# Causal attention: loop-free programs, and the query side's mask as matmuls of 64 rows

## The chip, the cores and the metric

The kernel runs on one core of a Trainium2 chip. The metric is the device time of one execution in microseconds (us). Five engines work side by side, each on its own list of instructions: TensorE (PE for its matmuls, PEld for its weight loads), VectorE (DVE), ScalarE (ACT), GpSimd (POOL) and SyncE (SP, which issues DMAs). They wait for each other through semaphores.

## The reference

Two transformer layers on x (2 x 1024 x 512), each an attention and a feed-forward part, all of them with a layernorm ahead of and behind them and a residual:

```
x = x + layernorm(attention0(layernorm(x)))     32 query heads, 8 key/value heads, width 16
x = x + layernorm(lora_experts(layernorm(x)))   dense 512x512 plus four experts of rank 8
x = x + layernorm(attention1(layernorm(x)))     32 query and 32 key/value heads, width 16
x = x + layernorm(gptq_swiglu(layernorm(x)))    4-bit weights, 512 -> 2 x 1376 -> 512

scores = einsum('bkgqd,bkmd->bkgqm', qg, k) / sqrt(16)
scores = where(tril(ones(s, s)), scores, -inf)  # s = 1024
out    = einsum('bkgqm,bkmd->bkgqd', softmax(scores), v)
```

The change lies in the attention, which both layers run through the same function.

## The kernel before

`attend` handles one layer in 16 units. A unit is four heads of one batch element, as two pairs; the two heads of a pair (e = 0 and 1) lie at partitions 0 to 63 and 64 to 127, so that their matmuls use the two halves of TensorE's rows. Values are float32; each head's q and k are stacked as three slots of 16, so a score has 48 rows to sum over.

A unit computes its scores twice. The *query side* (L696) has query rows on the partitions. It serves only to find each query's largest score: VectorE reads the scores from the PSUM bank and reduces them. The *key side* (L707) has key rows on the partitions. It has two more rows (50 in all), which subtract the maximum that the query side found, so ScalarE can apply exp directly (L802); GpSimd zeroes what lies above the diagonal (L654), and TensorE multiplies by v (L729, 17 columns of weights, one of them for the sum of the row). Later the output of a unit is turned (L737) and VectorE divides it by the sums (L875, L879).

Each side is cut into nine slots per pair (`QUERY_SLOTS`, `KEY_SLOTS`; an entry is a block of 128 rows and the range of columns it gets), so a unit has 18 queries and 18 keys. A slot fills one double bank, [128, 2, 512], with one or two pieces. A query piece that ends on its own block's diagonal needs the causal mask: five of the nine slots have such a piece, namely (3: 512 columns), (0: 128, and 2: 384), (1: 256, and 5: 256), (4: 128, and 6: 384) and (7: 512). VectorE masks such a piece as it reads it: for each of the two heads one instruction adds the tile `mask_q` to the scores, writes them back and keeps the largest (L845; the trace shows it as CUSTOM_DVE_ANT_0 with a read of the accumulator behind it). A piece without a diagonal is one plain maximum over both heads (L842). After a unit's last query, `split` turns its maxima into the key side's two rows (L858 to L867), which travel by DMA.

Order on TensorE: keys and queries alternate, and after every second key come the values of an earlier pair of keys, so a round is key, query, key, query, values. Queries run seven ahead of keys, and 25 queries stand ahead of the first key (`HEAD`). All entries share a ring of three double banks (`RING`): an entry waits until the one three places earlier has been read, a key by exp, a query by VectorE (`freed`).

The units 0, 1, 14 and 15 are straight code; units 2 to 13 are a hardware loop on every engine, with three units per pass and four passes (L627 SP, L661 POOL, L771 PE, L811 ACT, L892 DVE). Inside it the counts that are waited for come from registers.

`load_constants` builds the identity and `mask_q` on GpSimd at the start (L122 to L133).

Of the kernel before, what the change touches and what calls it, by code (L numbers as in the profile page):

```python
# [23 lines left out]
BF16 = mybir.dt.bfloat16  # L24
# [49 lines left out]
class Core:  # L74


    def __init__(self, nc, ctx, ins, out):
# [4 lines left out]
        self.mask_q = sb("mask_q", [P, 512], BF16)  # L82
# [22 lines left out]
def load_constants(k, w0):  # L105
# [4 lines left out]
    with ExitStack() as ctx:  # L110
# [12 lines left out]
        def _(pool):  # L123
            pool.memset(k.ident[:, :], 0.0).then_inc(filled, 1)
            pool.memset(k.mask_q[:, :], 0.0).then_inc(filled, 1)
            pool.memset(w0["bm"][:, :], 0.0).then_inc(filled, 1)
            pool.memset(k.half[:, :], -0.5)
            pool.wait_ge(filled, 3)
# [3 lines left out]
            pool.affine_select(out=k.mask_q[:, 512 - P:], in_=k.mask_q[:, 512 - P:], compare_op=ALU.is_ge, fill=MASKED, base=0,  # L132
                               pattern=[[-1, P]], channel_multiplier=1)  # L133
# [412 lines left out]
def attend(k, layer, kv_heads, scratch, units, stacks):  # L546
# [6 lines left out]
    with ExitStack() as ctx:  # L553
# [18 lines left out]
        q_scores_ready, scores_passed, q_used = sem("q_scores_ready"), sem("scores_passed"), sem("q_used")  # L572
# [27 lines left out]
        def _(sp):  # L600
# [26 lines left out]
            with sp.Fori(0, (UNITS - 4) // SETS) as three:  # L627
                for i in range(SETS):
                    load(three * SETS + SETS + i, i)
                    shift(three * SETS + 2 + i, (2 + i) % SETS)  # L630
# [5 lines left out]
        def _(pool):  # L636
# [24 lines left out]
            with pool.Fori(0, (UNITS - 4) // SETS) as three:  # L661
# [25 lines left out]
        def _(pe):  # L687
            def query(v, i, ahead, slot, turn, banks):
# [4 lines left out]
                for qt, a, b, at in placed(QUERY_SLOTS[s]):  # L693
                    for e in range(2):
                        rows = slice(e * HR, e * HR + SR)
                        mm = nc.tensor.matmul(banks[:, e, at:at + b - a], q_stack[slot][rows, p, qt * P:(qt + 1) * P],  # L696
                                              k_stack[slot][rows, p % KP, a:b], start=True, stop=True)
# [73 lines left out]
            with pe.Fori(0, (UNITS - 4) // SETS) as three:  # L771
# [14 lines left out]
        def _(act):  # L786
# [24 lines left out]
            with act.Fori(0, (UNITS - 4) // SETS) as three:  # L811
# [10 lines left out]
        def _(dve):  # L822
# [5 lines left out]
            def query(v, i, ahead, banks):  # L828
# [8 lines left out]
                dve.sem_inc(scores_passed, 1)  # L837
                for n, (qt, a, b, at) in enumerate(segs):
                    to = qt + (TPB // 2 if a else 0)
                    last = q_used if n + 1 == len(segs) else None  # L840
                    if b < (qt + 1) * P:
                        r = nc.vector.reduce_max(tile[:, 2 * p:2 * p + 2, to:to + 1], banks[:, :, at:at + b - a], AX.X)  # L842
                    else:
                        for e in range(2):
                            r = nc.vector.tensor_tensor_reduce(  # L845
                                out=banks[:, e, at:at + b - a], in0=banks[:, e, at:at + b - a], in1=k.mask_q[:, 512 - b + a:], scale=1.0, scalar=MASKED,
                                op0=ALU.add, op1=ALU.max, accum_out=tile[:, 2 * p + e, to:to + 1])
# [753 lines left out]
```

## Time and profile before

| what | us |
|---|---|
| median of three runs (2099.87 to 2100.52) | 2100.39 |
| the profiled execution | 2101.3 |
| its span | 2099.5 |
| attention of layer 0, from 120.40 to 632.00 | 511.60 |
| attention of layer 1, from 1007.00 to 1519.00 | 512.00 |

| engine | busy, us | share of the span |
|---|---|---|
| PE | 1811.6 | 86% |
| PEld | 819.9 | 39% |
| DVE | 1263.5 | 60% |
| ACT | 816.1 | 39% |
| POOL | 471.8 | 22% |

The mean granted clock of TensorE is 0.941 of its upper level. The shares are averages over stages that have nothing in common: in the feed-forward parts VectorE and ScalarE have little to do, while in the attention they and TensorE feed one another through three banks. So a share says little about what an edit to the attention is worth. That is read from the stretches of single units and from the waits of one round of keys and queries.

### The profile page before, as it was taken

To read this page: it belongs to the slowest core of one execution; us is meant where nothing else is said; L and a number is where in the kernel's file an instruction comes from. 1 tells how busy PE (TensorE), PEld (TensorE's weight loads), DVE (VectorE), ACT (ScalarE), POOL (GpSimd) and SP (SyncE) were. 2 spreads that over 40 slices of the span, in tenths; PEclk is the share of its full clock that TensorE was granted. 3 is DMA by queue.
4 is the path that set the end of the run, shared out by engine and by line. 5 is a ranking of instruction groups with operands and counts; after the bars stand their busy time and mean duration, and the time that the engine had idled before them with its cause. 6 is when DMAs were issued, how large, how long until landed. Compare 5 with 4: busy or idle time off the path is not lost. (4 is left out here: it accounts for less than half of the span.)

```text
span 2099.5 us, 31347 instructions
## 1 busy us (share of the span) xinstructions
PE 1811.6 (86%) x9072; PEld 819.9 (39%) x9072; DVE 1263.5 (60%) x3604; ACT 816.1 (39%) x1022; POOL 471.8 (22%) x847
## 2 busy tenths in 40 slices
PE   6958888888889897999688888888884999999998
PEld 3533333333334454444333333333342444444443
DVE  5588888787844554546788788878388321011111
ACT  2106666565674343110166565656732111111000
POOL 3312212211221212423022222212256320000000
PEclk9968999998999898999699999989997999999999
DMA  8441331331300000247024433433052210000000
GB/s 293 139 91 25 49 49 25 47 48 26 47 3 0 1 0 21 90 121 186 16 40 58 63 53 43 62 55 41 13 156 77 72 35 15 1 20 0 20 0 20
DMA packets 57848, 111.15 MB, mean 53 GB/s; under 512 B 19687, under 2 KB 20727, under 8 KB 57224
## 3 DMA queue, kind: packets, MB, share of 16 engines
q1 hardware_dynamic: 54104, 98.81, 22.9%
q0 software_dynamic: 2048, 9.51, 1.5%
q10 hardware_dynamic: 1584, 1.57, 0.2%
q8 instruction: 40, 0.66, 0.1%
q14 instruction: 72, 0.59, 0.1%
HBM read 77.36 MB, written 32.51 MB: 52 GB/s over the span
## 5 line engine op out<-in xcount | busy, mean ns | idle before, releaser
L802 ACT ACTIVATE att_probs<-banks 128x1024 f32<-128x1024 f32 x576 | 573.3, 1025 | 421.7 <-PE banks L707 420.5
L845 DVE CUSTOM_DVE_ANT_0 banks<-banks,mask_q 128x128 f32<-128x128 f32 (+3 forms) x1024 | 468.6, 527 | 29.8 <-PE banks L696 21.0
L696 PE MATMUL banks<-att_k_stack,att_q_stack 48*128 48x512 f32 (+3 forms) x1536 | 291.8, 419 | 105.8 <-ACT att_probs L802 65.2
L654 POOL TENSOR_SCALAR_AFFINE_SELECT att_probs<-att_probs 128x256 f32<-128x256 f32 x512 | 198.9, 406 | 789.4 <-ACT att_probs L802 782.3
L842 DVE TENSOR_REDUCE att_chunk_max<-banks 128x2 f32<-128x1024 f32 x256 | 312.2, 1225 | 85.1 <-PE banks L696 61.9
L707 PE MATMUL banks<-att_q_stack,att_k_stack 50*128 50x512 f32 (+3 forms) x1536 | 294.6, 427 | 74.0 <-DVE att_chunk_max L845 53.3
L729 PE MATMUL banks<-att_probs,att_v_unit 128*17 128x512 f32 (+3 forms) x3072 | 318.2, 511 | 6.4 <-POOL att_probs L654 2.6
L1456 PE MATMUL banks<-ffn_xT,w_gate_up 128*128 128x512 f32 (+1 forms) x704 | 305.8, 597 | 0.7 <-ACT ffn_xT L226 0.7
L707 PEld LDWEIGHTS banks<-att_q_stack,att_k_stack 50*128 50x128 f32 x1536 | 135.7, 196 | 351.7 <-DVE att_chunk_max L845 174.5
L696 PEld LDWEIGHTS banks<-att_k_stack,att_q_stack 48*128 48x128 f32 x1536 | 149.5, 203 | 193.5 <-ACT att_probs L802 108.1
L1456 PEld LDWEIGHTS banks<-ffn_xT,w_gate_up 128*128 128x128 f32 (+1 forms) x704 | 133.0, 189 | 172.4 <-issue 171.3
L431 PE MATMUL banks<-proj_xT,w_front 128*128 128x512 f32 x416 | 188.0, 606 | 5.8 <-ACT proj_xT L226 5.8
L1491 DVE TENSOR_TENSOR w_front<-banks,ffn_silu 128x512 f32<-128x512 f32 (+1 forms) x44 | 30.4, 692 | 248.6 <-PE banks L1456 246.1
L1470 PE MATMUL banks<-w_down,w_front 128*128 128x512 f32 (+1 forms) x352 | 152.0, 592 | 2.7 <-POOL w_down L1319 1.8
L845 DVE DVE_READ_ACCUMULATOR2_ANT att_chunk_max<- 128x1 f32 x1024 | 146.7, 143 | 0.0
L1046 PE MATMUL banks<-w_o,out_xT 128*128 128x512 f32 x256 | 120.7, 617 | 11.7 <-ACT out_xT L226 11.7
L943 POOL TENSOR_TENSOR ffn_tail_rstd<-ffn_tail_var,minus_half 128x1 f32<-128x1 f32 x32 | 23.5, 735 | 457.1 <-DVE ffn_tail_minus_mean L935 457.1
L1427 ACT ACTIVATE ffn_silu<-banks 128x512 f32<-128x512 f32 (+1 forms) x44 | 26.2, 596 | 247.5 <-PE banks L1456 247.5
L370 POOL TENSOR_TENSOR proj_straight<-proj_straight,proj_swapped 128x512 f32<-128x512 f32 x52 | 84.1, 1618 | 158.6 <-DVE proj_swapped L473 158.6
L431 PEld LDWEIGHTS banks<-proj_xT,w_front 128*128 128x128 f32 x416 | 79.4, 194 | 102.0 <-issue 98.0
L729 PEld LDWEIGHTS banks<-att_probs,att_v_unit 128*17 128x17 f32 x3072 | 62.4, 98 | 114.5 <-issue 91.6
L469 DVE TENSOR_TENSOR proj_straight<-banks,proj_cos 128x512 f32<-128x512 f32 x52 | 36.0, 692 | 114.5 <-PE banks L431 114.5
(119 smaller groups left out, 1415.1 us busy)
## 6 DMA issues: line engine op xcount, KB each, us to landing
att_q_stack<-q_parts SPq DMA_DIRECT2D x192, 128.0 KB, 4.5
q_parts<-proj_parts SPq DMA_DIRECT2D x32, 512.0 KB, 3.4
att_k_stack<-k_parts SPq DMA_DIRECT2D x96, 128.0 KB, 6.0
k_parts<-proj_parts SPq DMA_DIRECT2D x20, 512.0 KB, 2.8
att_k_stack<-k_parts SPq DMA_DIRECT2D x96, 64.0 KB, 4.1
gate_up_room<-in_qweight_gu SPq DMA_DIRECT2D x8, 688.0 KB, 5.4
x<-in_x SPq DMA_DIRECT2D x4, 1024.0 KB, 12.4
out<-x SPq DMA_DIRECT2D x16, 256.0 KB, 2.0
```

The lines of the kernel that those rows point to most:

```text
L370: pool.tensor_tensor(straight[i][:, :], straight[i][:, :], swapped[i][:, :], ALU.add).then_inc(rotated, 1)
L431: mm = nc.tensor.matmul(bank[:, :], wt[:, kt, col * P:(col + 1) * P], r["xT"][:, kt, :], start=(kt == 0), stop=(kt == KT - 1))
L654: pool.affine_select(out=block, in_=block, compare_op=ALU.is_ge, fill=0.0, base=0, pattern=[[0, 2], [1, P]], channel_multiplier=-1).then_i ...
L696: mm = nc.tensor.matmul(banks[:, e, at:at + b - a], q_stack[slot][rows, p, qt * P:(qt + 1) * P], k_stack[slot][rows, p % KP, a:b], start=T ...
L707: mm = nc.tensor.matmul(banks[:, e, at:at + b - a], k_stack[slot][rows, p % KP, kb * P:(kb + 1) * P], q_stack[slot][rows, p, a:b], start=T ...
L729: mm = nc.tensor.matmul(out_bank[h][32 * j:32 * j + VW, a - h * 512:b - h * 512], v_unit[slot][:, kb, j % GV, :], probs[(base + s) % PROB_ ...
L802: nc.scalar.activation(probs[(c * NS + s) % PROB_SETS][p][:, :, :], ring[(begin + pos) % RING][:, :, :], ACT.Exp, scale=1 / HD ** 0.5).the ...
L842: r = nc.vector.reduce_max(tile[:, 2 * p:2 * p + 2, to:to + 1], banks[:, :, at:at + b - a], AX.X)
L845: r = nc.vector.tensor_tensor_reduce(out=banks[:, e, at:at + b - a], in0=banks[:, e, at:at + b - a], in1=k.mask_q[:, 512 - b + a:], scale= ...
L1046: mm = nc.tensor.matmul(tail["banks"][t % tail["depth"]][:, :], r["xT"][:, kt, t * P:(t + 1) * P], w["o"][:, kt, :], start=(kt == 0), stop ...
L1456: mm = nc.tensor.matmul(bank[f % 2][0:ftile(f), :], wgu[:, kt, at + f * P:at + f * P + ftile(f)], r["xT"][:, kt, :], start=(kt == 0), stop ...
L1470: mm = nc.tensor.matmul(tail["banks"][t % tail["depth"]][:, :], hT[0:ftile(f), f, t * P:(t + 1) * P], wd[0:ftile(f), f, :], start=(f == 0) ...
```

## The change

Three things change, all of them in `attend` and in the constants it uses.

1. The five hardware loops become Python loops, so that every engine's program is straight code and each wait is for a constant.
2. On TensorE, each query piece with a diagonal gets four more matmuls behind its two: they add the mask to the scores in the bank. `mask_q` is now [128, 128]: each half of 64 rows holds MASKED above the diagonal. A new tile `pick` holds a shifted identity per half. The first two matmuls (128 columns) send mask rows 0 to 63 to query rows 0 to 63, the other two (64 columns) send them to query rows 64 to 127.
3. On VectorE every query is a plain maximum, one per piece; the slot with two pieces of 256 columns is one instruction.

```diff
-        self.mask_q = sb("mask_q", [P, 512], BF16)
+        self.pick = sb("pick", [P, HR + P], BF16)
+        self.mask_q = sb("mask_q", [P, P], BF16)
...
-            pool.wait_ge(filled, 3)
+            pool.wait_ge(filled, 4)
...
-            pool.affine_select(out=k.mask_q[:, 512 - P:], in_=k.mask_q[:, 512 - P:], compare_op=ALU.is_ge, fill=MASKED, base=0,
-                               pattern=[[-1, P]], channel_multiplier=1)
+            for n, at in enumerate((0, HR)):
+                half = slice(at, at + HR)
+                pool.wait_ge(filled, 5 + 2 * n)
+                pool.affine_select(out=k.pick[half, :], in_=k.pick[half, :], compare_op=ALU.not_equal, fill=1.0, base=HR,
+                                   pattern=[[-1, HR + P]], channel_multiplier=1).then_inc(filled, 1)
+                pool.affine_select(out=k.mask_q[half, :], in_=k.mask_q[half, :], compare_op=ALU.is_ge, fill=MASKED, base=0,
+                                   pattern=[[-1, P]], channel_multiplier=1).then_inc(filled, 1)
...
                 for qt, a, b, at in placed(QUERY_SLOTS[s]):
+                    diagonal = b == (qt + 1) * P
                     for e in range(2):
                         rows = slice(e * HR, e * HR + SR)
                         mm = nc.tensor.matmul(banks[:, e, at:at + b - a], q_stack[slot][rows, p, qt * P:(qt + 1) * P],
-                                              k_stack[slot][rows, p % KP, a:b], start=True, stop=True)
+                                              k_stack[slot][rows, p % KP, a:b], start=True, stop=not diagonal)
+                    if not diagonal:
+                        continue
+                    end = at + b - a
+                    for e in range(2):
+                        rows = slice(e * HR, (e + 1) * HR)
+                        nc.tensor.matmul(banks[:, e, end - P:end], k.pick[rows, HR:HR + P], k.mask_q[rows, :], start=False, stop=False)
+                    for e in range(2):
+                        rows = slice(e * HR, (e + 1) * HR)
+                        mm = nc.tensor.matmul(banks[:, e, end - HR:end], k.pick[rows, 0:P], k.mask_q[rows, 0:HR], start=False, stop=True)
...
-            with pe.Fori(0, (UNITS - 4) // SETS) as three:
+            for three in range((UNITS - 4) // SETS):
...
-                dve.sem_inc(scores_passed, 1)
-                for n, (qt, a, b, at) in enumerate(segs):
-                    to = qt + (TPB // 2 if a else 0)
-                    last = q_used if n + 1 == len(segs) else None
-                    if b < (qt + 1) * P:
+                if len(segs) == 2 and segs[1][3] == 256:
+                    at = [qt + (TPB // 2 if a else 0) for qt, a, _, _ in segs]
+                    nc.vector.reduce_max(tile[:, 2 * p:2 * p + 2, at[0]:at[1] + 1:at[1] - at[0]],
+                                         banks[:, :, :].rearrange("p e (n w) -> p e n w", n=2), AX.X).then_inc(q_used, 1)
+                else:
+                    for n, (qt, a, b, at) in enumerate(segs):
+                        to = qt + (TPB // 2 if a else 0)
                         r = nc.vector.reduce_max(tile[:, 2 * p:2 * p + 2, to:to + 1], banks[:, :, at:at + b - a], AX.X)
-                    else:
-                        for e in range(2):
-                            r = nc.vector.tensor_tensor_reduce(
-                                out=banks[:, e, at:at + b - a], in0=banks[:, e, at:at + b - a], in1=k.mask_q[:, 512 - b + a:], scale=1.0, scalar=MASKED,
-                                op0=ALU.add, op1=ALU.max, accum_out=tile[:, 2 * p + e, to:to + 1])
-                    if last is not None:
-                        r.then_inc(last, 1)
+                    r.then_inc(q_used, 1)
```

The loops of SP, POOL, ACT and DVE are changed as the one of PE that is shown.

How it moves instructions: the first place is TensorE in the first unit of layer 0, at a second query of a round, with two pieces of 256 columns, and the values behind it. `banks0` to `banks2` are the ring, `banks3` the output; L707 is a key, L696 a query, L729 values. Before:

```order
L707 MATMUL banks1<-att0_q_stack0,att0_k_stack0 128x512 x2
L696 MATMUL banks2<-att0_k_stack2,att0_q_stack2 128x256 x4
L729 MATMUL banks3<-att0_probs0_0,att0_v_unit0 17x512 x2
L729 MATMUL banks3<-att0_probs0_1,att0_v_unit0 17x512 x2
L707 MATMUL banks0<-att0_q_stack0,att0_k_stack0 128x512 x2
```

The same place after, where the key is L724, the query L704, the values L746, and L711 and L714 are the mask's matmuls:

```order
L724 MATMUL banks1<-att0_q_stack0,att0_k_stack0 128x512 x2
L704 MATMUL banks2<-att0_k_stack2,att0_q_stack2 128x256 x2
L711 MATMUL banks2<-mask_q,pick 128x128 x2
L714 MATMUL banks2<-mask_q,pick 128x64 x2
L704 MATMUL banks2<-att0_k_stack2,att0_q_stack2 128x256 x2
L711 MATMUL banks2<-mask_q,pick 128x128 x2
L714 MATMUL banks2<-mask_q,pick 128x64 x2
L746 MATMUL banks3<-att0_probs0_0,att0_v_unit0 17x512 x2
L746 MATMUL banks3<-att0_probs0_1,att0_v_unit0 17x512 x2
L724 MATMUL banks0<-att0_q_stack0,att0_k_stack0 128x512 x2
```

Eight matmuls have come in between the query and the values, four behind each piece; the order of keys, queries and values is the same.

The second place is VectorE at the end of the loop's body, where a masked pass over two pieces of 256 columns, two plain passes and a masked one follow each other. L892 is the loop itself, L832 the increment of a semaphore. Before:

```order
L845 ISA banks2,att0_chunk_max<-banks2,mask_q 128x256
L845 ISA att0_chunk_max 128x1
L832 ISA
L842 TENSOR_REDUCE att0_chunk_max<-banks1 128x2
L892 REGISTER_ALU
L892 COMPARE_AND_BRANCH
L842 TENSOR_REDUCE att0_chunk_max<-banks0 128x2
L845 ISA banks2,att0_chunk_max<-banks2,mask_q 128x128
L845 ISA att0_chunk_max 128x1
```

And after, where L856 is the maximum of two pieces at once and L861 the one of a piece:

```order
L856 TENSOR_REDUCE att0_chunk_max<-banks2 128x2x2
L861 TENSOR_REDUCE att0_chunk_max<-banks1 128x2
L861 TENSOR_REDUCE att0_chunk_max<-banks0 128x2
L861 TENSOR_REDUCE att0_chunk_max<-banks2 128x2 x2
L861 TENSOR_REDUCE att0_chunk_max<-banks1 128x2 x2
```

The branch is gone, and each masked pass, of two instructions with their reads per piece, has become one reduction per piece or one in all.

## Rows read from the trace of the kernel before

**Rows 1.** Busy time by stretches: stretch, length, PE, PEld, DVE, ACT, POOL, granted clock, DMA.
```profile
178.60:207.10 28.50, 24.78 (x208) 10.44 (x200) 26.12 (x79) 18.93 (x20) 6.46 (x17) 1.00 0.31 45
265.30:294.50 29.20, 24.63 (x208) 10.44 (x200) 26.17 (x78) 18.81 (x20) 6.46 (x17) 1.00 0.31 44
294.50:329.10 34.60, 28.34 (x208) 12.16 (x200) 26.19 (x78) 18.89 (x20) 6.46 (x17) 0.85 0.24 37
387.50:421.70 34.20, 28.11 (x208) 11.83 (x200) 26.07 (x78) 18.92 (x20) 6.46 (x17) 0.85 0.24 37
480.10:515.80 35.70, 29.53 (x208) 13.06 (x200) 26.27 (x79) 18.92 (x20) 6.46 (x17) 0.81 0.25 36
1178.70:1213.50 34.80, 28.01 (x207) 11.85 (x200) 25.96 (x78) 18.91 (x20) 6.80 (x17) 0.85 0.35 48
1271.90:1305.30 33.40, 26.98 (x208) 11.58 (x200) 25.97 (x79) 18.92 (x20) 6.79 (x17) 0.90 0.38 50
1363.70:1399.80 36.10, 29.38 (x207) 13.05 (x200) 26.10 (x78) 18.91 (x20) 6.80 (x17) 0.81 0.35 46
```

**Rows 2.** Timeline in the loop, 1185 to 1200: start, us, engine, line, operation [idle before].
```profile
1185.40 0.19 PEld L707 LDWEIGHTS banks<-att_q_stack,att_k_stack 50*128 50x128 f32 x2 [0.85 <-DVE att_chunk_max L845]
...
1186.04 2.00 ACT L802 ACTIVATE att_probs<-banks 128x1024 f32<-128x1024 f32 x2 [1.10 <-PE banks L707]
...
1187.12 0.19 PEld L696 LDWEIGHTS banks<-att_k_stack,att_q_stack 48*128 48x128 f32 x2 [0.46 <-ACT att_probs L802]
...
1187.55 0.13 PEld L729 LDWEIGHTS banks<-att_probs,att_v_unit 128*17 128x17 f32 x8 [0.24 <-issue]
...
1187.83 1.22 DVE L842 TENSOR_REDUCE att_chunk_max<-banks 128x2 f32<-128x1024 f32 x1
...
1188.53 0.19 PEld L707 LDWEIGHTS banks<-att_q_stack,att_k_stack 50*128 50x128 f32 x2 [0.85 <-issue]
...
1189.11 0.19 PEld L707 LDWEIGHTS banks<-att_q_stack,att_k_stack 50*128 50x128 f32 x2 [0.28 <-DVE att_chunk_max L842]
...
1192.68 1.23 DVE L842 TENSOR_REDUCE att_chunk_max<-banks 128x2 f32<-128x1024 f32 x1 [3.63 <-issue]
```

**Rows 3.** Timeline of a round in straight code, 188.2 to 191.5.
```profile
188.30 0.19 PEld L707 LDWEIGHTS banks<-att_q_stack,att_k_stack 50*128 50x128 f32 x2 [0.85 <-DVE att_chunk_max L845]
...
188.41 0.19 PEld L696 LDWEIGHTS banks<-att_k_stack,att_q_stack 48*128 48x128 f32 x2
188.64 0.40 PE L696 MATMUL banks<-att_k_stack,att_q_stack 48*128 48x512 f32 x2
...
188.85 1.94 ACT L802 ACTIVATE att_probs<-banks 128x1024 f32<-128x1024 f32 x2 [0.84 <-PE banks L707]
...
189.92 0.30 PEld L696 LDWEIGHTS banks<-att_k_stack,att_q_stack 48*128 48x128 f32 x4 [0.69 <-ACT att_probs L802]
...
190.41 0.13 PEld L729 LDWEIGHTS banks<-att_probs,att_v_unit 128*17 128x17 f32 x8 [0.19 <-issue]
```

**Rows 4.** Timeline where a unit's last query is followed by the next unit.
```profile
205.72 0.19 PEld L696 LDWEIGHTS banks<-att_k_stack,att_q_stack 48*128 48x128 f32 x2 [0.70 <-ACT att_probs L802]
...
207.14 0.19 PEld L707 LDWEIGHTS banks<-att_q_stack,att_k_stack 50*128 50x128 f32 x2 [0.21 <-issue]
...
207.54 0.70 DVE L845 CUSTOM_DVE_ANT_0 banks<-banks,mask_q 128x512 f32<-128x512 f32 x1 [0.17 <-DVE att_max_turned L867]
...
209.00 0.50 PE L707 MATMUL banks<-att_q_stack,att_k_stack 50*128 50x512 f32 x2 [1.13 <-DVE att_chunk_max L845]
```

**Rows 5.** Busy time of the first unit's opening queries, columns as in rows 1.
```profile
123.97:147.44 23.47, 13.83 (x44) 5.96 (x44) 23.41 (x74) 0.00 (x0) 0.00 (x0) 0.50 0.36 50
```

**Rows 6.** Timeline of VectorE there: six plain maxima in a row.
```profile
137.91 6.89 DVE L842 TENSOR_REDUCE att_chunk_max<-banks 128x2 f32<-128x1024 f32 x6
```

**Rows 7.** Timeline of TensorE where the first key enters.
```profile
155.85 0.80 PE L707 MATMUL banks<-att_q_stack,att_k_stack 50*128 50x512 f32 x2 [0.74 <-DVE att_chunk_max L845]
```

**Rows 8.** Timeline of GpSimd at the start: the last constant.
```profile
2.44 0.29 POOL L132 TENSOR_SCALAR_AFFINE_SELECT mask_q<-mask_q 128x128 bf16<-128x128 bf16 x1
```

More of the change, by code:

```diff
@@ L124, in _ @@
             pool.memset(k.ident[:, :], 0.0).then_inc(filled, 1)
+            pool.memset(k.pick[:, :], 0.0).then_inc(filled, 1)
             pool.memset(k.mask_q[:, :], 0.0).then_inc(filled, 1)
@@ L571, in attend @@
         k_scores_ready, exp_done, pv_done = sem("k_scores_ready"), sem("exp_done"), sem("pv_done")
-        q_scores_ready, scores_passed, q_used = sem("q_scores_ready"), sem("scores_passed"), sem("q_used")
+        q_scores_ready, max_done, q_used = sem("q_scores_ready"), sem("max_done"), sem("q_used")
         split_chain, max_ready, shift_stored = sem("split_chain"), sem("max_ready"), sem("shift_stored")
@@ L626, in _ @@
             shift(1, 1)
-            with sp.Fori(0, (UNITS - 4) // SETS) as three:
+            for three in range((UNITS - 4) // SETS):
                 for i in range(SETS):
@@ L660, in _ @@
             stage(2, 2)
-            with pool.Fori(0, (UNITS - 4) // SETS) as three:
+            for three in range((UNITS - 4) // SETS):
                 for i in range(SETS):
@@ L770, in _ @@
             period(1, NORMAL, FIRST, start_of(1), 1, 0)
-            with pe.Fori(0, (UNITS - 4) // SETS) as three:
+            for three in range((UNITS - 4) // SETS):
                 for c in range(2, SETS + 2):
@@ L810, in _ @@
             act_unit(1, NORMAL, start_of(1), 1)
-            with act.Fori(0, (UNITS - 4) // SETS) as three:
+            for three in range((UNITS - 4) // SETS):
                 for c in range(2, SETS + 2):
@@ L891, in _ @@
             dve_unit(1, NORMAL, start_of(1))
-            with dve.Fori(0, (UNITS - 4) // SETS) as three:
+            for three in range((UNITS - 4) // SETS):
                 for c in range(2, SETS + 2):
```

## The prediction, made before the changed kernel had run

> **What bounds the kernel now.** I read the busy time by stretches first, cut where one unit's maxima end and the next begin. A unit that runs in straight code takes 28.5 us, one inside the hardware loop 29.2, and a unit that crosses the loop's back edge 33.4 to 36.1, with the granted clock at 0.81 to 0.90 [rows 1]. VectorE and TensorE look about equally full (26.1 and 24.8 of 28.5), so shares decide nothing, and I followed the waits along one round of two keys and two queries. In the loop a key's weights go in at 1185.40, its exp starts at 1186.04, the second query enters at 1187.12, values at 1187.55 and the next key at 1188.53 [rows 2]. A round is 0.64 + 1.08 + 0.43 + 0.98 = 3.13; nine of them and the turn of the output make the unit. The reader is to see that VectorE is not on this ring: the second query waits for the bank that the first key's exp empties (three entries earlier in the ring of banks), values stand behind that query on TensorE, and the next key behind values. The first query of a round has room, since the exp ends only some 1.7 after the key. In straight code the same ring reads 188.30, 188.85, 189.92, 190.41 [rows 3]: from key to exp it is 0.55 and no longer 0.64, because the wait there is for a constant and not for a register; a round is 3.04.
>
> VectorE is late at one place. After a unit's last query it works out the unit's maxima, so the next query, in at 205.72, is only taken up at 207.54, and the key that needs that query's bank enters at 209.00, 1.86 after the key before it at 207.14, with 1.13 of waiting for VectorE [rows 4]; elsewhere key follows key by 0.58 (1188.53 to 1189.11) [rows 2].
>
> **The change part by part.** The sum is made against the profiled execution, 2101.3 with a span of 2099.5, 0.9 above the median of 2100.4.
>
> *Straight programs.* Each layer has 12 units in the loop and three back edges. The six stretches with an edge take 34.6, 34.2, 35.7, 34.8, 33.4 and 36.1, which is 33.6 over six units of 29.2 [rows 1]. At the edge VectorE sits 3.63 without a releaser [rows 2], and TensorE behind it falls towards the lower clock. Without a branch nothing else is late there. The other part is 29.2 to 28.5 for 24 units, 16.8. Together -50.4. The two first and the two last units are straight already and gain nothing.
>
> *Masks on TensorE.* Each diagonal piece gets two pairs of bf16 matmuls (128 columns, then 64), one of a pair in each row group. Ten of a unit's 18 queries have a diagonal, but only the second query of a round is on the ring: five of the ten, two with one diagonal piece and three with two. Prices: a pair of weight loads holds the weights for 0.11 (188.30 to 188.41), and from key to query it is 0.34 (to 188.64), so a 512-column pair of streams takes 0.23, one of 128 columns 0.06, one of 64 0.03 [rows 3]. One piece: the second mask's load begins when the first mask starts, so 0.11 + 0.03 = 0.14. Two pieces of 128 and 384: now 0.11 + 0.11 + 0.17 = 0.39 (the trace has 0.49 from 189.92 to values at 190.41; the other 0.10 is the step to values); afterwards 0.11 four times (the first load and the three pairs before the wide piece), 0.17, 0.11 and 0.03, together 0.75, so 0.36 more. A unit pays 2 x 0.14 + 3 x 0.36 = 1.36. Fourteen units a layer pay it and the next-to-last pays 0.50: 2 x (14 x 1.36 + 0.50) = +39.1.
> No bf16 matmul is in this trace. Below, the loads vanish and only streams remain: 0.09 and 0.18, 0.72 a unit, +20.7. A gain is excluded, as the streams stand between query and values on the ring. Above, the two row groups go one after the other: 0.36 and 0.80, 3.12 a unit, +89.7. I take the middle one: the nearest rows are pairs of 48 rows, which load together in 0.11.
>
> *Query passes on VectorE.* A masked pass (two instructions and two readings) becomes one or two plain reduces. Along most of the ring this hides behind the exp and buys nothing. At the unit boundary it buys: pass and hop to the key are 1.46 for a masked one (207.54 to 209.00) and 1.28 for a plain one (1187.83 to 1189.11) [rows 2, 4], and two of them, the unit's last and the next unit's first, stand ahead of the late key: 0.36. The key then comes 1.50 after the one before it, and its query 1.61, where the ring asks for 1.62 (188.30 to 189.92) [rows 3], so all of it counts: 28 boundaries, -10.1. Bounds: nothing, or 0.45 each with the key's own stream, -12.6.
>
> *The opening queries.* Before the first key 18 queries keep VectorE busy for 23.41 of 23.47 us, at a clock of 0.50. Eight are plain at 1.15 (6.89 for six), so the ten masked ones take 14.2; as reduces they need 11.5 and, as an estimate, 0.1 for each of four second instructions: 2.3 less. Five more masked queries stand ahead of the first key at 155.85, which waits for VectorE: 1.2 less [rows 5 to 7]. Together 3.5 a layer, -7.0; bounds nothing (at half the clock TensorE's masks cost double and may show) and -8.1.
>
> *Constants.* GpSimd has five selects in a chain where there were two, at 0.29 each [rows 8], and the loads of the first stage stand behind them: 0 to 1.4, taken as +0.7.
>
> Sum: -50.4 + 39.1 - 10.1 - 7.0 + 0.7 = -27.7. From the median 2100.4 that is 2072.7, forecast 2073.
>
> Where values follow a query, with tiles of another shape, the step is 0.43 (1187.12 to 1187.55) and not the 0.34 from key to query [rows 2, 3]: a change of shape costs 0.09. The Trainium skill, "TensorEngine Tiling (Array Packing)", section Key Properties, has a change of tiling mode drain the engine, and the 0.09 agrees. By its wording 48 and 64 rows are the same mode, so nothing would drain; if row count or type matters as well, it is the second rival below.
> The Trainium skill, "TensorE: Matmul & The Clock Gate", section Weight-path perf modes, has weights of 128 columns that are not FP32 loaded faster, about twice as fast by its measurement. No row here shows it; by that rule the time would be near the first rival.
>
> **The rivals.**
> 1. *Cheap masks*: the bf16 loads hide almost wholly. One piece 0.09, two pieces 0.21 (the query's own second load still shows a little), 0.81 a unit, +23.3, sum -43.5: 2057. For: half the bytes per weight. Against: every 128-column load here holds 0.11.
> 2. *A drain at each change between query and mask*: 0.09 more for one piece (the way out is already paid at values), 0.27 for two; 2.35 a unit, +67.5, sum +0.7: 2101. For: the 0.09 at values. Against: keys of 50 and queries of 48 rows follow each other without it.
> 3. *Row groups one after the other* (slower): 3.12 a unit on the ring, +89.7, sum +22.9: 2123. It decides from 2.3 a unit, where it eats the 66.8 that the other parts give. For: most of the added matmuls are too short to cover each other's loads. Against: the two matmuls of a pair take one stream's time now.
> 4. *Straight code stalls too*: if the wait at the edge is for code, 18 more units of code have to arrive, and if as much waiting comes back elsewhere the 33.6 are lost: 2106. Against: the straight units of this trace run at 28.5 without such a wait.
>
> **How the numbers follow.** Forecast 0.48 (its own range 2062 to 2084: opening queries and boundary at their bounds, masks a fifth off), cheap masks 0.29, drain 0.09, one after the other 0.06, stalls 0.06, something unnamed 0.02. The range starts at the lowest masks with the best bounds, -50.4 + 20.7 - 12.6 - 8.1 = -50.4, so 2050, and reaches up to the drain, 2102: 0.85 of the chance. A measurement of this kernel can tell about 0.2%, 4.2 us, from no change. Faster by more than that: the first two cases and a little of the third, 0.79. Within it: most of the drain case, 0.08. Slower: the rest, 0.13.
>
> **What will show it.** Units of one length, a granted clock of 1.00 through the layer's middle and no idle VectorE without a releaser: the straight code is right. Rounds of 3.04 with a plain second query, 3.18 with one piece and 3.40 with two: the masks are sized right. A key 1.5 after the key before it at the boundary: VectorE's part is right. The prediction is wrong if rounds with two pieces pass 3.6 (drain, or one after the other) or stay under 3.3 (cheap), if a masked first query lengthens its round as well (then the ring is not what I read), or if TensorE or VectorE stops without a releaser inside units.

## The result and the profile after

The changed kernel takes 2048.0 us (median of four, 2046.35 to 2049.53) where the kernel before takes 2100.4. The ratio is 0.9751, 95% interval 0.9734 to 0.9768. The forecast was 2073 with a range of 2050 to 2102: the sign is right, the gain of 52.4 is nearly twice the 27.7 forecast, and the time lies just outside the range. The profiled execution took 2047.0, its span is 2045.3.

The busy time of single units after, columns as in [rows 1]:

```profile
288.10:316.92 28.82, 25.50 (x268) 12.13 (x264) 23.70 (x29) 18.66 (x21) 6.49 (x17) 1.00 0.31 44
...
1113.11:1141.93 28.82, 25.50 (x268) 12.13 (x264) 23.70 (x28) 18.66 (x21) 6.83 (x17) 1.00 0.44 58
```

The units behind a layer's first are alike now (28.81 to 28.85), and the granted clock is at its upper level in them. Of the two lengths in [rows 1], 29.2 in the loop and 28.5 in straight code, and the six stretches of 33 to 36, one length is left, 28.82. By the forecast it would have been 29.5: 28.5, plus 1.36 for the masks, less 0.36 at the unit boundary.

The timeline of the changed kernel at a unit boundary, which answers to [rows 3, 4]: L724 is a key, L704 a query, L711 and L714 the mask, L746 values, L861 the plain maximum.

```profile
173.09 0.18 PEld L724 LDWEIGHTS banks<-att_q_stack,att_k_stack 50*128 50x128 f32 x2 [0.21 <-issue]
...
173.09 3.74 DVE L861 TENSOR_REDUCE att_chunk_max<-banks 128x2 f32<-128x1024 f32 x4
...
174.37 0.19 PEld L724 LDWEIGHTS banks<-att_q_stack,att_k_stack 50*128 50x128 f32 x2 [0.58 <-DVE att_chunk_max L861]
...
174.71 0.19 PEld L704 LDWEIGHTS banks<-att_k_stack,att_q_stack 48*128 48x128 f32 x2 [0.15 <-ACT att_probs L819]
...
174.87 0.10 PEld L711 LDWEIGHTS banks<-mask_q,pick 64*128 64x128 bf16 x2
...
174.89 0.10 PEld L714 LDWEIGHTS banks<-mask_q,pick 64*128 64x128 bf16 x2
...
174.95 0.19 PEld L704 LDWEIGHTS banks<-att_k_stack,att_q_stack 48*128 48x128 f32 x2
...
175.43 0.13 PEld L746 LDWEIGHTS banks<-att_probs,att_v_unit 128*17 128x17 f32 x8
...
176.41 0.19 PEld L724 LDWEIGHTS banks<-att_q_stack,att_k_stack 50*128 50x128 f32 x2 [0.85 <-issue]
```

Two readings. The masked second query of two pieces takes 0.72 from its entry to values (174.71 to 175.43), where it took 0.49 before [rows 3]: 0.23 and not the forecast 0.36. The next load begins 0.02 after a mask's load (174.87 to 174.89), not 0.11. And the late key comes 1.28 after the one before it (173.09 to 174.37), where it was 1.86 [rows 4] and 1.50 was forecast; the query behind it is released by exp, 1.62 after the first key. The late key still waits for VectorE (0.58), but the ring no longer does.

A one-piece query, timeline of the same kernel, takes 0.53 to values (0.43 unmasked, [rows 2]): 0.10, forecast 0.14. Elsewhere in the trace it is 0.54, so 0.11.

```profile
200.41 0.19 PEld L704 LDWEIGHTS banks<-att_k_stack,att_q_stack 48*128 48x128 f32 x2 [0.78 <-ACT att_probs L819]
200.75 0.10 PEld L711 LDWEIGHTS banks<-mask_q,pick 64*128 64x128 bf16 x2 [0.16 <-issue]
...
200.94 0.13 PEld L746 LDWEIGHTS banks<-att_probs,att_v_unit 128*17 128x17 f32 x8
```

The slot with two pieces of 256 columns takes 0.71 (from 293.39 to 294.10) where it takes 0.43 without masks (317.06 to 317.49 in the kernel no_mask below): 0.28. A unit has two masked second queries at 0.11, two at 0.23 and one at 0.28, together 0.96. From key to key, rounds of the unit at 288 are 3.03 with a plain second query, 3.14 to 3.15 with one masked piece and 3.32 to 3.33 with two; the forecast was 3.04, 3.18 and 3.40.

### The profile page after: what moved, and what is told of

Its sections match the earlier page's. It is cut to its first block and busy times, and to the rows that moved or that the text cites. A ratio compares the mean times of both kernels' runs of the same rounds, so it can differ in the third digit from the quotient of the medians.

```text
span 2045.3 us, 30020 instructions
## 1 busy us (share of the span) xinstructions
PE 1817.9 (89%) x11120; PEld 866.5 (42%) x11120; DVE 1185.0 (58%) x2004; ACT 810.8 (40%) x1022; POOL 474.1 (23%) x851
## 3 DMA queue, kind: packets, MB, share of 16 engines
q8 instruction: 83, 1.36, 0.3%
## 5 line engine op out<-in xcount | busy, mean ns | idle before, releaser
L861 DVE TENSOR_REDUCE att_chunk_max<-banks 128x2 f32<-128x1024 f32 (+2 forms) x640 | 626.5, 1008 | 125.0 <-PE banks L714 74.4
L704 PE MATMUL banks<-att_k_stack,att_q_stack 48*128 48x512 f32 (+3 forms) x1536 | 318.7, 425 | 102.6 <-ACT att_probs L819 84.4
L746 PE MATMUL banks<-att_probs,att_v_unit 128*17 128x512 f32 (+3 forms) x3072 | 305.3, 492 | 7.5 <-ACT att_probs L819 3.4
L724 PE MATMUL banks<-att_q_stack,att_k_stack 50*128 50x512 f32 (+3 forms) x1536 | 279.2, 405 | 16.1 <-DVE att_chunk_max L861 13.1
L704 PEld LDWEIGHTS banks<-att_k_stack,att_q_stack 48*128 48x128 f32 x1536 | 154.1, 197 | 180.2 <-ACT att_probs L819 144.9
L724 PEld LDWEIGHTS banks<-att_q_stack,att_k_stack 50*128 50x128 f32 x1536 | 129.7, 187 | 233.7 <-issue 102.2
L438 PE MATMUL banks<-proj_xT,w_front 128*128 128x512 f32 x416 | 188.2, 606 | 5.8 <-ACT proj_xT L233 5.8
L711 PE MATMUL banks<-mask_q,pick 64*128 64x128 bf16 x1024 | 124.2, 239 | 0.0
L412 ACT ACTIVATE units<-banks 128x128 f32<-128x128 f32 (+3 forms) x32 | 14.1, 440 | 229.1 <-PE banks L451 224.6
L1483 PEld LDWEIGHTS banks<-w_down,w_front 128*128 128x128 f32 (+1 forms) x352 | 67.1, 192 | 87.2 <-issue 85.5
L966 ACT ACTIVATE ffn_tail_rows<-banks,ffn_tail_shift,ffn_tail_rstd 128x512 f32<-128x512 f32 x32 | 24.9, 778 | 196.9 <-POOL ffn_tail_shift L958 196.9
```

What stands on the lines that cost most here:

```text
L438: mm = nc.tensor.matmul(bank[:, :], wt[:, kt, col * P:(col + 1) * P], r["xT"][:, kt, :], start=(kt == 0), stop=(kt == KT - 1))
L711: nc.tensor.matmul(banks[:, e, end - P:end], k.pick[rows, HR:HR + P], k.mask_q[rows, :], start=False, stop=False)
L724: mm = nc.tensor.matmul(banks[:, e, at:at + b - a], k_stack[slot][rows, p % KP, kb * P:(kb + 1) * P], q_stack[slot][rows, p, a:b], start=T ...
L746: mm = nc.tensor.matmul(out_bank[h][32 * j:32 * j + VW, a - h * 512:b - h * 512], v_unit[slot][:, kb, j % GV, :], probs[(base + s) % PROB_ ...
L1483: mm = nc.tensor.matmul(tail["banks"][t % tail["depth"]][:, :], hT[0:ftile(f), f, t * P:(t + 1) * P], wd[0:ftile(f), f, :], start=(f == 0) ...
```

## The experiments

Each change below is made to the changed kernel unless it says otherwise. The kernel before had medians of 2101.3, 2101.9 and 2103.9 beside the three groups of runs; ratios are against these. Single executions of one changed kernel lie 2 to 12 apart, those of the kernel before 10 to 23, so a difference of a few us between two of these kernels is not to be read closely.

### Straight code alone

The five loops unrolled in the kernel before, VectorE still masking.

```diff
-            with pe.Fori(0, (UNITS - 4) // SETS) as three:
+            for three in range((UNITS - 4) // SETS):
```

> Only the five loops are unrolled; VectorE still masks. Theory (the loops were priced rightly, the masks too dear and VectorE's relief too cheap): the 33.6 of the back edges and the 16.8 of the loop units go and nothing else, 2100 - 50 = 2050, units of 28.5 throughout. Rival (straight code is worth more than forecast, because the first unit and the layer's tail also waited for the loop): 2030, and the rest of the change then costs 18.

Measured: 2051.2, ratio 0.9747 (0.9687 to 0.9808). The theory's 2050 holds, the rival's 2030 does not. A unit by its busy times:

```profile
323.25:351.72 28.47, 24.75 (x204) 10.43 (x200) 26.12 (x79) 18.92 (x20) 6.49 (x17) 1.00 0.31 45
```

### Without the masks, and with both kinds

> The changed kernel without the matmuls that add the mask: the maxima are taken over unmasked scores. Theory: what the mask matmuls cost on the ring is 1.0 us a unit (two rounds at 0.10, two at 0.29, one at 0.23), 28 units, so 2048 - 29 = 2019, every round of two plain queries 3.04. Rival (the mask matmuls hide, VectorE now sets the round): 2040 or more. By the prediction's 1.36 a unit it would be 2009.

> The changed kernel with VectorE's old masked passes kept, so that TensorE's masks are paid without their relief. Theory: straight code 2050 plus masks 29 = 2079 or a little more, the relief being worth 31 (0.62 for each of 28 units, 13 in the two openings and first units). The prediction's 17 for the relief gives 2065. Rival (straight code worth 70, relief as forecast): 2065 as well, told apart by straight_only.

In no_mask the four matmuls of each masked piece are gone; both_masks has VectorE's pass of the kernel before, with a wide tile of its own for it:

```diff
-                        nc.tensor.matmul(banks[:, e, end - P:end], k.pick[rows, HR:HR + P], k.mask_q[rows, :], start=False, stop=False)
...
-                        mm = nc.tensor.matmul(banks[:, e, end - HR:end], k.pick[rows, 0:P], k.mask_q[rows, 0:HR], start=False, stop=True)
```

```diff
-                if len(segs) == 2 and segs[1][3] == 256:
...
+                    if b < (qt + 1) * P:
                         r = nc.vector.reduce_max(tile[:, 2 * p:2 * p + 2, to:to + 1], banks[:, :, at:at + b - a], AX.X)
-                    r.then_inc(q_used, 1)
+                    else:
+                        for e in range(2):
+                            r = nc.vector.tensor_tensor_reduce(
+                                out=banks[:, e, at:at + b - a], in0=banks[:, e, at:at + b - a], in1=k.mask_v[:, 512 - b + a:], scale=1.0, scalar=MASKED,
+                                op0=ALU.add, op1=ALU.max, accum_out=tile[:, 2 * p + e, to:to + 1])
...
```

Measured: no_mask 2023.7, ratio 0.9610 (0.9550 to 0.9670); both_masks 2070.7, ratio 0.9845 (0.9783 to 0.9907). A unit of no_mask:

```profile
312.02:339.86 27.84, 23.16 (x204) 10.35 (x200) 23.78 (x29) 18.63 (x21) 6.46 (x17) 1.00 0.33 46
```

And of both_masks, with its first unit ahead of it:

```profile
155.84:178.96 23.12, 20.36 (x156) 10.02 (x156) 17.50 (x43) 12.34 (x13) 6.47 (x17) 0.67 0.01 1
...
324.58:353.70 29.12, 26.03 (x274) 12.14 (x264) 26.27 (x78) 18.69 (x20) 6.46 (x17) 1.00 0.31 44
```

With straight_only and the changed kernel this is a square of four unit lengths: 28.47 with neither, 29.12 with the masks alone, 27.84 with plain maxima alone, 28.82 with both. The masks cost 0.65 where VectorE is slow and 0.98 where it isn't. Most of the difference lies in two rounds, taken from key to key. In the round at the unit boundary the late key waits for VectorE's old passes anyway, and the masks add 0.07 there (3.56 to 3.63); beside plain maxima they add 0.25 (3.08 to 3.33). In the round with the output's turn, which carries no mask, they come with 0.10 less beside the old passes (3.58 to 3.48); why was not looked at. The plain maxima give 0.30 beside masks, all of it at the boundary, and 0.63 without them: 0.48 at the boundary (3.56 to 3.08) and 0.11 in the round with the output's turn (3.58 to 3.47).

In times: masks 19.5 (2051.2 to 2070.7) and plain maxima -22.7 (2070.7 to 2048.0); in the other order plain maxima -27.5 (2051.2 to 2023.7) and masks 24.3 (2023.7 to 2048.0). no_mask lies 5 above its theory's 2019, and its rival, that VectorE would set the round, falls. both_masks lies 8 below its theory's 2079 and 6 above the 2065 of the prediction's smaller relief: the theory's relief of 31 was too large.

### The masks in float32

```diff
-        self.pick = sb("pick", [P, HR + P], BF16)
-        self.mask_q = sb("mask_q", [P, P], BF16)
+        self.pick = sb("pick", [P, HR + P], F32R)
+        self.mask_q = sb("mask_q", [P, P], F32R)
```

> The changed kernel with the two tiles of the mask's matmuls in float32 (as the scores are) and not bf16. Theory (a mask's loads are short because the weights have two bytes): a mask load then holds as long as a score's, 0.11 from one to the next, the price goes from 0.96 a unit to the forecast 1.36, 2048 + 11 = 2059. Rival (the loads hide behind the streams whatever the type): 2048, masked rounds unchanged at 3.14 and 3.33.

Measured: 2065.8, ratio 0.9817 (0.9771 to 0.9864), units of 29.25. The rival falls. The theory holds for the unit (0.43 more); the time lies 7 above its 2059, in good part since the stretch of each layer's first unit is longer too (29.2 between its first two sets of maxima, 27.1 and 26.7 in the changed kernel). The timeline of its weight loads at a two-piece query (L710 the query, L717 and L720 the mask, L752 values):

```profile
176.34 0.18 PEld L710 LDWEIGHTS banks<-att_k_stack,att_q_stack 48*128 48x128 f32 x2
176.45 0.19 PEld L717 LDWEIGHTS banks<-mask_q,pick 64*128 64x128 f32 x2
176.56 0.19 PEld L720 LDWEIGHTS banks<-mask_q,pick 64*128 64x128 f32 x2
176.67 0.19 PEld L710 LDWEIGHTS banks<-att_k_stack,att_q_stack 48*128 48x128 f32 x2
176.78 0.19 PEld L717 LDWEIGHTS banks<-mask_q,pick 64*128 64x128 f32 x2
176.96 0.19 PEld L720 LDWEIGHTS banks<-mask_q,pick 64*128 64x128 f32 x2
177.19 0.13 PEld L752 LDWEIGHTS banks<-att_probs,att_v_unit 128*17 128x17 f32 x8
```

Load follows load by 0.11 until the wide piece streams, as the forecast had it, and the query takes 0.85 to values: 0.36 over the 0.49 of [rows 3], the forecast to the hundredth. The unit is 1.41 longer than without masks (29.25 against 27.84; forecast 1.36). The run changes the streamed mask together with the weights; that the loads make the difference is read from their distance, 0.11 here and 0.02 in bf16. In the grouped rows of the two kernels a mask's load is half as long in bf16. The changed kernel:

```profile
L714 PEld LDWEIGHTS banks<-mask_q,pick 64*128 64x128 bf16 x412 | 20.8, 98 | 0.0
L711 PEld LDWEIGHTS banks<-mask_q,pick 64*128 64x128 bf16 x412 | 20.0, 94 | 20.6 <-issue 12.2
```

The one in float32:

```profile
L717 PEld LDWEIGHTS banks<-mask_q,pick 64*128 64x128 f32 x414 | 39.5, 187 | 2.3
```

The Trainium skill, "TensorE: Matmul & The Clock Gate", section Weight-path perf modes, has weights of 128 columns that are not FP32 load about twice as fast; 94 to 98 ns against 187 agree.

### One matmul of 128 rows per head

```diff
...
-                        nc.tensor.matmul(banks[:, e, end - P:end], k.pick[rows, HR:HR + P], k.mask_q[rows, :], start=False, stop=False)
-                    for e in range(2):
-                        rows = slice(e * HR, (e + 1) * HR)
-                        mm = nc.tensor.matmul(banks[:, e, end - HR:end], k.pick[rows, 0:P], k.mask_q[rows, 0:HR], start=False, stop=True)
+                        mm = nc.tensor.matmul(banks[:, e, end - P:end], k.pick[:, :], k.mask_q[:, :], start=False, stop=True)
```

> The changed kernel with one matmul of 128 rows and 128 columns per head instead of two of 64 rows. Theory (a change of the tile's shape costs 0.09, as where values follow a query, so the 64 rows are what makes the masks cheap): one more change per masked piece and two where scores follow, 0.09 for one piece and 0.27 for two, 1.0 a unit, 2048 + 28 = 2076. Rival (half as many loads, shape is of no matter): 2040 to 2048.

Measured: 2091.2, ratio 0.9949 (0.9931 to 0.9966), units of 30.11. The rival falls: half the matmuls cost more than twice as much (2.27 a unit over no_mask, against 0.98). The theory has the sign and not the size: 43 above the changed kernel where it had 28. The timeline at a two-piece query (L703 the query, L709 the mask, L741 values):

```profile
207.71 0.19 PEld L703 LDWEIGHTS banks<-att_k_stack,att_q_stack 48*128 48x128 f32 x2 [0.17 <-ACT att_probs L814]
...
207.97 0.11 PEld L709 LDWEIGHTS banks<-mask_q,pick 128*128 128x128 bf16 x2
...
208.19 0.19 PEld L703 LDWEIGHTS banks<-att_k_stack,att_q_stack 48*128 48x128 f32 x2
...
208.78 0.13 PEld L741 LDWEIGHTS banks<-att_probs,att_v_unit 128*17 128x17 f32 x8
```

It takes 1.07 to values, 0.35 more than with 64 rows, where the theory had 0.27. The query behind a mask of 128 rows starts 0.22 after it (207.97 to 208.19), the one behind two masks of 64 rows 0.06 after the second (174.89 to 174.95). The prediction's second rival, a drain between query and mask, is thereby absent for 64 rows beside 48. For 128 rows there is such a stop on both sides of the mask; whether it is the drain was not told apart from another cause, that each head's mask now takes all rows, so that the two heads' masks can't run side by side.

### The loops kept, with and without the masks

The changed kernel with its five loops restored, and the same without the mask's matmuls, so that its maxima are taken over unmasked scores.

```diff
-            for three in range((UNITS - 4) // SETS):
+            with pe.Fori(0, (UNITS - 4) // SETS) as three:
```

> Masks and plain maxima as in the changed kernel, the five hardware loops as before. Theory: the parts add, so it lies 50 above the changed kernel: 2098, with back edges of 5 each. Rival (VectorE's old passes, which had to catch up behind the edge, are part of what an edge costs): edges of 3 or less, 2086 or below.

> The kernel with masks and plain maxima inside the hardware loops, without the mask's matmuls (maxima over unmasked scores). Theory (TensorE's longer loop body is what makes its back edges 6 to 12 us and not 5): edges fall to the 5 of the kernel before, units to 28.7, 2119 - 28 - 20 = 2071. Rival (the edges grew because VectorE's program changed): they stay at 6 to 12, 2091.

Measured: loops_kept 2119.5, ratio 1.0074 (1.0044 to 1.0104), 0.7% slower than before; loops_no_mask 2043.8, ratio 0.9715 (0.9690 to 0.9740). Both theories miss, the first by 22 and the second by 27, and both rivals fall; what the second names as the cause holds, but the edges fall to nothing and not to 5. Busy times of loops_kept, three units with a back edge behind one without:

```profile
259.84:289.79 29.95, 25.89 (x276) 12.25 (x268) 23.77 (x28) 18.81 (x21) 6.49 (x17) 1.00 0.27 43
289.79:328.76 38.97, 32.28 (x266) 15.00 (x260) 23.80 (x28) 18.59 (x20) 6.49 (x17) 0.78 0.15 34
...
487.65:529.75 42.10, 35.23 (x268) 16.63 (x264) 23.89 (x28) 18.72 (x21) 6.49 (x17) 0.72 0.17 32
1189.71:1226.07 36.36, 29.72 (x268) 13.94 (x264) 23.77 (x29) 18.74 (x21) 6.83 (x17) 0.86 0.36 47
```

Of loops_no_mask, the second with a back edge:

```profile
257.51:286.50 28.99, 23.67 (x212) 10.43 (x204) 23.90 (x28) 18.91 (x21) 6.46 (x17) 1.00 0.32 44
286.50:314.97 28.47, 22.98 (x201) 10.26 (x196) 23.80 (x28) 18.38 (x21) 6.46 (x17) 1.00 0.30 45
```

There the edge costs nothing at all, though the loop is still there: the six units with an edge take 28.47 to 28.75, as the others do. In the kernel before VectorE stood 3.63 at the edge without a releaser [rows 2]; the profile has 78 of its instructions a unit there, and with 28 that wait is gone. In loops_kept it is TensorE that stands so, before its next key, and VectorE waits for it (timeline):

```profile
298.95 0.13 PEld L746 LDWEIGHTS banks<-att_probs,att_v_unit 128*17 128x17 f32 x8 [0.25 <-issue]
...
303.31 0.79 PE L724 MATMUL banks<-att_q_stack,att_k_stack 50*128 50x512 f32 x2 [3.30 <-issue]
...
304.56 1.23 DVE L861 TENSOR_REDUCE att_chunk_max<-banks 128x2 f32<-128x1024 f32 x1 [4.27 <-PE banks L704]
```

The two kernels differ in the mask's matmuls alone, so these bring the wait: 201 to 212 matmuls a unit without it, 266 to 276 with it. The Trainium skill, "Runtime: NRT & Kernel Launch", section Instruction fetch mechanics, has a taken branch wait for its code when the target has left a small window of it; a wait that comes and goes with one engine's program agrees. That the length is what counts was not varied by itself.

So in this kernel straight code has no price of its own: it gives 49 beside VectorE's masks (2100.4 to 2051.2), 20 beside plain maxima without masks (2043.8 to 2023.7), and 72 in the changed kernel (2119.5 to 2048.0).

### Masked queries first

A table of 18 entries sets the order of a unit's queries; all nine first queries of the rounds are masked, and one second query of one piece.

```diff
-                s, p = divmod(i, PAIRS)
+                s, p = QUERY_ORDER[i]
```

> The changed kernel with a unit's queries in another order: all nine first queries of the rounds are masked ones, of the second queries only one (a single piece). Theory (only the second query of a round is on the ring): four of the five masked second queries leave the ring, 0.86 of 0.96 a unit, 28 units: 2048 - 24 = 2024. Rival (a mask costs its time wherever it stands, since TensorE is full): 2048.

Measured: 2031.2, ratio 0.9652 (0.9607 to 0.9698): 16.8 below the changed kernel, faster than both. Its weight loads in a round whose first query has two masked pieces (L726 key, L706 query, L713 mask, L748 values):

```profile
317.80 0.19 PEld L726 LDWEIGHTS banks<-att_q_stack,att_k_stack 50*128 50x128 f32 x2 [0.85 <-DVE att_chunk_max L863]
...
318.21 0.10 PEld L713 LDWEIGHTS banks<-mask_q,pick 64*128 64x128 bf16 x2
...
319.43 0.19 PEld L706 LDWEIGHTS banks<-att_k_stack,att_q_stack 48*128 48x128 f32 x2 [0.59 <-ACT att_probs L821]
...
319.86 0.13 PEld L748 LDWEIGHTS banks<-att_probs,att_v_unit 128*17 128x17 f32 x8 [0.24 <-issue]
...
320.84 0.19 PEld L726 LDWEIGHTS banks<-att_q_stack,att_k_stack 50*128 50x128 f32 x2 [0.85 <-DVE att_chunk_max L863]
```

The round is 3.04, the straight ring of [rows 3], with two masked pieces in it: there a masked first query is free, and the rival falls. The unit is 28.2 and not the expected 28.0. The boundary is not the cause: the late key comes 1.39 after the one before it, but that round is 3.03, from 314.77 to the 317.80 above. The difference is in the round with the output's turn (L756):

```profile
333.00 0.30 PEld L726 LDWEIGHTS banks<-att_q_stack,att_k_stack 50*128 50x128 f32 x4 [0.21 <-issue]
333.22 0.19 PEld L706 LDWEIGHTS banks<-att_k_stack,att_q_stack 48*128 48x128 f32 x2
...
333.95 0.86 PEld L756 LDWEIGHTS banks<-ident,att_out_and_sums 128*128 128x128 f32 x8
...
336.93 0.30 PEld L726 LDWEIGHTS banks<-att_q_stack,att_k_stack 50*128 50x128 f32 x4 [0.85 <-DVE units L894]
```

It takes 3.93, where the changed kernel takes 3.47 (307.50 to 310.97). Here the turn stands behind the first query, and with two masked pieces it begins 0.73 after that query and not 0.44 (307.73 to 308.17). The one masked second query is in this round too. So a masked first query is free in the other eight rounds, and not in this one.

### Values at another place

To shorten the ring itself, values were moved ahead of the second query (values_first, and with the reordered queries reorder_values_first), and between first query and second key (mid_values, with the reordered queries; mid_values4 takes the values of two rounds before).

```diff
...
+                    if after == "k" and kind == "q":
+                        old_values()
                     freed(pe, v, order, before, pos)
```

In the mid_values kernels the line ahead is another, so that values come before every second key; mid_values4 also sets `VALUES_AFTER` to 4 and shifts the copies of the output by a round:

```diff
+                    if kind == "k" and done % PAIRS == 0:
...
+                            values(v, done // PAIRS, c % SETS, c * NS)
...
                     freed(pe, v, order, before, pos)
```

> The changed kernel with the values of a round ahead of its second query on TensorE, not behind it. Theory (the ring is key, exp, second query, values, key): values now fill the time in which the second query waits for exp, the next key follows the second query, the ring shrinks from 3.04 to about 2.25, and VectorE's two passes (2 x 1.23, 1.37 with two pieces) set the round: units of about 25.8, 2048 - 84 = 1964. Rival (GpSimd's masks and the exp of the round before hold the values up): units of 28 or more, 2025 and up.

> Both: the masked queries first and the values ahead of the second query. Theory (with values moved VectorE sets the round, so the place of the masks no longer matters): within 6 of values_first, 1960. Rival (TensorE is now full and each mask costs its time): the same as values_first as well, but with rounds longer than VectorE's passes, 2.5 and more with no idle TensorE.

> The reordered queries, and the values of a round between its first query and its second key. Theory (values_first lost because the second key waits for the maxima of the query just ahead of the first key, 1.5, with values behind it; here values fill that wait): the second key comes 1.7 after the first, VectorE's passes of 1.23 set the round, 2.5 to 2.6, units of 25.6, 2031 - 73 = 1958. Rival (values now come too soon for the exp and GpSimd's zeros of the round before, and hold the second key up): units of 27.5 or more, 2011 and up.

> As mid_values, and the values are those of two rounds before and not of one. Theory: nothing that values need is late any more; if mid_values shows the rival's wait, this takes it away, units of 25.6, 1958; if it doesn't, the two are alike within 5. Rival (exp then waits for the third buffer of probabilities): slower than mid_values.

Measured: 2123.0, ratio 1.0092 (1.0063 to 1.0122); 2095.4, ratio 0.9964 (0.9945 to 0.9983); 2170.0, ratio 1.0322 (1.0297 to 1.0347); 2093.4, ratio 0.9959 (0.9941 to 0.9976). All four theories miss by 130 and more. The rival of values_first has the time (2025 and up) with another reason than the timeline shows, and the rival of mid_values4 falls. The timeline of values_first:

```profile
335.56 0.13 PEld L746 LDWEIGHTS banks<-att_probs,att_v_unit 128*17 128x17 f32 x8 [0.24 <-issue]
...
336.55 0.18 PEld L704 LDWEIGHTS banks<-att_k_stack,att_q_stack 48*128 48x128 f32 x2 [0.85 <-issue]
...
337.15 0.19 PEld L724 LDWEIGHTS banks<-att_q_stack,att_k_stack 50*128 50x128 f32 x2
...
337.38 2.36 DVE L862 TENSOR_REDUCE att_chunk_max<-banks 128x4 f32<-128x1024 f32 x2 [1.10 <-PE banks L714]
...
338.66 0.19 PEld L724 LDWEIGHTS banks<-att_q_stack,att_k_stack 50*128 50x128 f32 x2 [0.64 <-DVE att_chunk_max L862]
```

The second query now comes late, at 336.55; VectorE is idle 1.10 for it, and the second key at 338.66, three entries behind that query, waits for its maximum with values queued behind it: 3.5 a round. Values between first query and second key only swap the two queries' parts, as the timeline of mid_values4 shows:

```profile
300.86 0.19 PEld L706 LDWEIGHTS banks<-att_k_stack,att_q_stack 48*128 48x128 f32 x2 [0.96 <-ACT att_probs L819]
...
301.58 0.13 PEld L748 LDWEIGHTS banks<-att_probs,att_v_unit 128*17 128x17 f32 x8
...
304.18 0.19 PEld L706 LDWEIGHTS banks<-att_k_stack,att_q_stack 48*128 48x128 f32 x2 [0.96 <-ACT att_probs L819]
```

The first query now waits for the exp of the key three entries ahead of it, values stand behind it, and the masked queries are on this ring again: 3.32 a round. In mid_values a unit takes 31.64 and in mid_values4 30.39, so values of the round just before are also late there, as the rival said; that is 35 of the 77 between them. Most of the rest lies behind each layer's last maxima, where values in mid_values wait 0.88 for an exp (618.02) and the granted clock is 0.59 from 620 to 645; it was not taken apart further. With three banks each query waits for an exp and each key for a maximum; no place tried was better for the values than behind the second query.

## Why the prediction was off

**The ring: right.** Rounds with a plain second query are 3.03 to 3.04, masked first queries lengthen no round of the changed kernel, and masks cost where it said, in five second queries of a unit.

**The masks: wrong, the step that failed.** It reads "I take the middle one: the nearest rows are pairs of 48 rows, which load together in 0.11". Those rows are float32. With float32 masks the forecast's 0.36 is measured exactly and its 1.36 a unit comes out as 1.41; in bf16 a load takes half as long and the second of two begins 0.02 after the first, so the prices are 0.11, 0.23 and 0.28 and a unit pays 0.98. This term was forecast at +39.1 and is +24.3 (2023.7 to 2048.0), or +19.5 beside VectorE's old passes. The first rival, with 0.81 a unit, was nearer than the forecast, though rounds with two pieces do not fall under 3.3, its sign; the sentence beside it, on bf16 weights, was the one to weigh more.

**Plain maxima: right in kind, too small.** The opening queries were forecast at 2.3 + 1.2 a layer and gave 2.6 + 1.3 in the first (27.5 to 24.9 for the stretch to the first maxima). The boundary was forecast at 0.36 a unit and gave 0.30 beside the masks, 0.48 without them, and there the round with the output's turn gave another 0.11, which the forecast had at nothing. What was not in the sum is the first unit, which runs partly at the lower clock level: with plain maxima it takes 20.7 and not 23.1. Busy times of the changed kernel at the opening, which answers to [rows 5], and in the first unit, to be read against that of both_masks above:

```profile
120.73:145.61 24.88, 19.57 (x132) 11.31 (x132) 24.05 (x29) 0.00 (x0) 0.53 (x2) 0.50 0.35 48
...
152.05:172.74 20.69, 17.80 (x148) 9.08 (x152) 16.03 (x18) 12.17 (x13) 6.50 (x17) 0.78 0.01 2
```

The granted clock is 0.78 in it and was 0.67. What brings the upper level earlier was not taken apart, and it is not the plain maxima alone: between its first two sets of maxima no_mask has the same passes on VectorE and takes 26.5 at 0.70 in layer 0, 29.3 at 0.58 in layer 1. So a few us of this gain may hang on when the clock rises, and not on the passes. With openings and first units the plain maxima give 22.7 beside the masks and 27.5 without (forecast 17.1).

**Straight code: right in its sum, wrong as a part of its own.** -50.4 was forecast and -49.2 measured beside VectorE's masks. But the edge's wait lay in VectorE's program, and the changed kernel, which shortens this program, adds matmuls that bring a wait on TensorE: there the unrolling is worth 72. The forecast's term fits because it was priced on the kernel before. In that order the parts are -49.2 for straight code, -27.5 for plain maxima and +24.3 for the masks, -52.4 together, against -50.4, -17.1 and +39.1 (and +0.7 for constants). The masks are the largest miss, 14.8 of the 24.7; the plain maxima add 10.4.

**Constants: small.** The first query comes 0.13 later (120.60 to 120.73); forecast +0.7.

**The rivals.** There is no drain between 48 and 64 rows (0.06 from the last mask's load to the next query's), row groups do not go one after the other (a pair of masks loads in 0.10), and straight code does not stall: its units are of one length.

## What to carry to other kernels

Price an added matmul by a row of its own type: a load of two-byte weights is not one of float32. Put what an engine must do extra where nothing waits for it, here the masks on the first query of a round, which gave 17 us for a table. Here a hardware loop's cost belonged to the engine whose program waited at its edge: more instructions on another engine brought it back, and fewer on the right one removed it without unrolling.

## What the runs showed that was not expected

The same loops cost 34 us in edges with 78 VectorE instructions a unit, nothing with 28, and 51 with 28 (the six units with an edge against 29.75) once TensorE had some 270 matmuls a unit where it had 204. And a mask of 128 rows costs 1.07 to values where two of 64 rows cost 0.72, with half as many instructions.
